# Quantised cross attention: one preparation block, and half of the units' probabilities turned by DMA

**Trace summary.** The page is one execution under the profiler, slowest core; times in us unless marked ns, Lnnn a source line. Parts: engine busy times, 40 slices in busy tenths (PEclk is TensorE's granted clock), DMA queues, the critical chain, the costliest instruction groups (busy, mean ns, idle before and its releaser), DMA issues. The chain is left out here.

```text
span 2232.0 us, 25765 instructions
## 1 busy us (share of the span) xinstructions
PE 1867.5 (84%) x8925; PEld 1087.0 (49%) x8926; DVE 1219.6 (55%) x2196; ACT 828.3 (37%) x1445; POOL 375.3 (17%) x384
## 2 busy tenths in 40 slices
PE   6899599853747676659999879999887999999998
PEld 4566246542312222535555543456555555655555
DVE  3457522466549998589999745435643222222223
ACT  3257211235246563258888621125421111111111
POOL 0100202010109996500000011120140000000000
PEclk9999699976878999855555589998997999999999
DMA  1100000110000000100000000000003323233320
GB/s 75 61 1 2 20 0 22 50 43 1 26 0 1 0 1 1 68 1 1 1 1 1 1 29 0 0 1 1 1 11 98 88 83 98 82 93 88 84 81 19
DMA packets 25005, 68.94 MB, mean 31 GB/s; under 512 B 3456, under 2 KB 10880, under 8 KB 23488
## 3 DMA queue, kind: packets, MB, share of 16 engines
q1 hardware_dynamic: 24896, 67.55, 9.8%
HBM read 66.23 MB, written 1.31 MB: 30 GB/s over the span
## 5 line engine op out<-in xcount | busy, mean ns | idle before, releaser
L2344 PE MATMUL psum<-XT,l3f_wgu 128*128 128x512 f32 x768 | 337.4, 592 | 0.0
L2386 DVE TENSOR_TENSOR l3f_h<-l3f_silu,psum 128x512 f32<-128x512 f32 x96 | 66.0, 688 | 363.4 <-ACT l3f_silu L2370 363.4
L2344 PEld LDWEIGHTS psum<-XT,l3f_wgu 128*128 128x128 f32 x768 | 145.9, 190 | 163.8 <-issue 161.4
L424 POOL TENSOR_TENSOR rstd<-var,minus_half 128x1 f32<-128x1 f32 x104 | 66.3, 637 | 906.5 <-DVE var L395 906.5
L2370 ACT ACTIVATE l3f_silu<-psum 128x512 f32<-128x512 f32 x96 | 57.3, 597 | 431.0 <-PE psum L2344 431.0
L2335 PE MATMUL psum<-l3f_wd,l3f_h 128*128 128x256 f32 x784 | 177.1, 379 | 0.0
L1627 POOL TENSOR_TENSOR l_drive<-l_area,l_xpad 128x512 f32<-128x512 f32 x128 | 158.5, 1270 | 90.4 <-ACT l_xpad L1645 90.4
L1930 ACT ACTIVATE l2x_rings<-psum,l2x_mx,l2x_q_s 128x1024 f32<-128x1024 f32 x128 | 154.2, 1205 | 47.5 <-DVE l2x_mx L1888 46.1
L2335 PEld LDWEIGHTS psum<-l3f_wd,l3f_h 128*128 128x128 f32 x784 | 149.0, 190 | 40.7 <-issue 23.0
L1601 PE MATMUL psum<-l_drive,consts 128*128 128x512 f32 x256 | 136.1, 635 | 37.8 <-DVE l_drive L1692 37.8
L1886 DVE TENSOR_REDUCE l2x_mx<-psum 128x1 f32<-128x1024 f32 x128 | 156.0, 1218 | 10.1 <-PE psum L1853 8.5
(11 more groups left out here) (440 smaller groups left out, 3059.4 us busy)
## 6 DMA issues: line engine op xcount, KB each, us to landing
l3f_wgu<-in_expert_gu SPq DMA_DIRECT2D x48, 256.0 KB, 2.6
l3f_c_all<-token_weights SPq DMA_DIRECT2D x32, 384.0 KB, 4.2
l3f_c_all<-token_weights SPq DMA_DIRECT2D x32, 256.0 KB, 4.5
l3f_wd<-in_expert_down SPq DMA_DIRECT2D x48, 128.0 KB, 2.5
l3f_c_all<-token_weights SPq DMA_DIRECT2D x32, 128.0 KB, 4.3
arena<-in_pack SPq DMA_DIRECT2D x1, 3660.0 KB, 12.4
arena<-in_pack SPq DMA_DIRECT2D x1, 3277.0 KB, 10.3
arena<-in_pack SPq DMA_DIRECT2D x1, 2688.0 KB, 9.9
```

Of the source, the lines that this page charges most:

```text
L2344: last = nc.tensor.matmul(k.bank(2 * half + n), wgu[:, slot, c, n * P:(n + 1) * P], k.XT[:, c, half * HALF:(half + 1) * HALF], start=c == ...
```

**Starting point.**

| what | value |
|---|---|
| device time, three runs | 2238.48 us median (2233.66 to 2270.75) |
| profiled execution, its own time | 2233.78 us |
| its span | 2232.0 us |
| mean granted TensorE clock over the span | 0.861 |
| TensorE matmul busy | 1867.5 us (84%) |
| VectorE busy | 1219.6 us (55%) |
| ScalarE busy | 828.3 us (37%) |
| GpSimd busy | 375.3 us (17%) |

**Reference program.**

```python
def _L2_xattn_ref(x, cond, Wq, bq, Wkv, bkv, Wp, bp):     # x, cond: 4 x 256 rows of 256, one sequence of 1024
    def _fq_sym(x, axis):
        s = jnp.maximum(jnp.max(jnp.abs(x), axis=axis, keepdims=True) / 127.0, 1e-08)
        return jnp.clip(jnp.round(x / s), -127.0, 127.0) * s
    def _fq_unsigned(x, axis):
        s = jnp.maximum(jnp.max(x, axis=axis, keepdims=True) / 255.0, 1e-08)
        return jnp.clip(jnp.round(x / s), 0.0, 255.0) * s
    q = (x @ Wq + bq).reshape(1, 1024, 16, 16)            # 16 heads of 16
    kv = (cond @ Wkv + bkv).reshape(1, -1, 2, 16, 16)
    k, v = kv[:, :, 0], kv[:, :, 1]
    q, k, v = (heads first, q scaled by 16 ** -0.5)
    q, k, v = _fq_sym(q, axis=-1), _fq_sym(k, axis=-1), _fq_sym(v, axis=2)
    attn = jax.nn.softmax(jnp.einsum('bhqd,bhkd->bhqk', q, k), axis=-1)
    out = jnp.einsum('bhqk,bhkd->bhqd', _fq_unsigned(attn, axis=-1), v)
    return out (rows again, heads joined) @ Wp + bp
```

**Change tried.** The four blocks of the preparation become one. Its order is keys, queries, values, and it works in halves of four tiles. ScalarE copies all the projections out of their banks and makes the three bf16 parts of k, VectorE subtracts them; the padding alone is cleared, by VectorE; q's factor goes into its scales, and its three equal parts are written by one rounding instruction; GpSimd scales v; ScalarE and VectorE alternate in copying the turned banks. In the loop the factor 255 goes into the exponential's bias as log 255. Rounding adds and subtracts a large constant and writes bf16. Even units are turned by TensorE into one bank and copied by ScalarE; odd units are turned by a DMA that SyncE issues, 256 KB each, from SBUF to SBUF. The scores have three pairs of banks, the outputs one bank, and the product with the values follows seven units after the scores (before: four). The bias step of even units stays on VectorE, behind the rounding of an earlier unit; that of odd units moves to ScalarE.

Removed lines that the kernel before shows are cut to their first.

```diff
@@ -28,6 +29,7 @@
+LOG_255 = math.log(255.0)
@@ -1718,16 +1720,6 @@
         layernorm_in(k, "l2_out", rows_out(wout, yT, D, chunks), times=2.0)
 
-def fake_quantised(k, dve, x, groups, size, m, inv, t):
...
 def l2_xattn(k, w):
 
@@ -1741,7 +1733,6 @@
     groups = TILES * heads
     wq, wk, wv, wp = (w(n, DC) for n in ("wq", "wk", "wv", "wp"))
     bq, bk, bv, bp = (w(n) for n in ("bq", "bk", "bv", "bp"))
-    F16 = mybir.dt.float16
     with ExitStack() as ctx:
         q, kk = k.sb(ctx, "l2x_q", [P, TILES, D]), k.sb(ctx, "l2x_k", [P, TILES, D])
         vT = k.sb(ctx, "l2x_vT", [P, DC, T])
@@ -1752,193 +1743,300 @@
         vTi, v = k.sb(ctx, "l2x_vTi", [P, DC, T], BF16), k.sb(ctx, "l2x_v", [P, TILES, D], BF16)
         mx, sums = k.sb(ctx, "l2x_mx", [P, 4, 2]), k.sb(ctx, "l2x_sums", [P, 2, heads])
 
-        rings = k.sb(ctx, "l2x_rings", [P, 6 * T])
+        rings = k.sb(ctx, "l2x_rings", [P, 5 * T])
         e = rings[:, :3 * T].rearrange("p (n t) -> p n t", n=3)
-        e16 = rings[:, 3 * T:9 * T // 2].bitcast(F16).rearrange("p (n t) -> p n t", n=3)
-        pT = rings[:, 9 * T // 2:].bitcast(BF16).rearrange("p (n c t) -> p n c t", n=3, c=TILES)
+        whole = rings[:, 3 * T:5 * T].bitcast(BF16).rearrange("p (n t) -> p n t", n=4)
+        pT = q_stack[:, :, :, :].rearrange("p i h s -> p (i h s)")[:, :6 * T].rearrange("p (m n c t) -> p m n c t",
+                                                                                       m=2, n=3, c=TILES)
         k_stack = rings[:, :TILES * heads * slot // 2].bitcast(BF16).rearrange("p (i h s) -> p i h s", i=TILES, h=heads)
-        o, oT, f16_id = q, vT, k.sb(ctx, "l2x_id", [P, P], F16)
...
+        o, oT = q, vT
+
+        of_tiles = lambda t, half: t[:, 4 * half:4 * half + 4, :].rearrange("p i (h d) -> p (i h) d", d=hd)
+        of_groups = lambda t, half: t[:, half * groups // 2:(half + 1) * groups // 2]
+        spread = lambda t, half: of_groups(t, half).unsqueeze(2).broadcast_to([P, groups // 2, hd])
+        k_part = lambda n, half: (k_stack[:, 4 * half:4 * half + 4, :, n * hd:(n + 1) * hd]
+                                  .rearrange("p i h d -> p (i h) d"))
+        pad = lambda stack: stack[:, :, :, 3 * hd:].rearrange("p i h d -> p (i h) d")
+        thrice = lambda x: x.unsqueeze(2).broadcast_to([P, groups // 2, 3, hd])
+        q_parts = lambda half: (q_stack[:, 4 * half:4 * half + 4, :, :3 * hd]
+                                .rearrange("p i h (n d) -> p (i h) n d", d=hd))
+
+        turns, n_groups = 20, 38
+        on_act = lambda g: g < turns or g % 2 == 0
+        acts = lambda g: sum(on_act(n) for n in range(g + 1))
+        names = ("filled", "copied_by_act", "copied_by_dve", "biased", "pads_cleared", "k_scaled", "k_split",
+                 "k_rest", "q_rounded", "v_scale", "v_scaled", "v_rounded")
+        (filled, copied_by_act, copied_by_dve, biased, pads_cleared, k_scaled, k_split, k_rest, q_rounded, v_scale,
+         v_scaled, v_rounded) = (k.sem("l2x_" + n) for n in names)
+
+        def wait_for_copied(eng, g):
+            if on_act(g):
+                eng.wait_ge(copied_by_act, acts(g))
+            else:
+                eng.wait_ge(copied_by_dve, g + 1 - acts(g))
+
+        with nc.Block("l2x_prepare") as block:
+            @block.tensor
+            def _(pe):
+                def rows_of(g, xT, w_):
+                    for c in range(DC):
+                        last = nc.tensor.matmul(k.bank(g % 8)[:, :D], xT[:, c, g % 8 * P:(g % 8 + 1) * P], w_[:, c, :],
+                                                start=c == 0, stop=c == DC - 1, skip_group_check=True)
+                    last.then_inc(filled, 1)
+
+                def turn(g, i, rows, at):
+                    return nc.tensor.matmul(k.bank(g % 8).bitcast(BF16)[:, at:at + P], rows, k.identity_bf[:, :],
+                                            start=True, stop=True, is_transpose=True, skip_group_check=True)
+
+                for g in range(16):
+                    if g >= 8:
+                        wait_for_copied(pe, g - 8)
+                    rows_of(g, k.ctxT if g < 8 else k.XT, wk if g < 8 else wq)
+                for g in range(16, 20):
+                    wait_for_copied(pe, g - 8)
+                    m, cols = half_of(g - 16)
+                    for c in range(DC):
+                        last = nc.tensor.matmul(k.bank(g % 8), wv[:, c, m * P:(m + 1) * P], k.ctxT[:, c, cols],
+                                                start=c == 0, stop=c == DC - 1, skip_group_check=True)
+                    last.then_inc(filled, 1)
+                pe.wait_ge(k_split, 6)
+                pe.wait_ge(pads_cleared, 2)
+                for g in range(20, 28):
+                    wait_for_copied(pe, g - 8)
+                    h = 2 * (g - 20)
+                    for i in range(TILES):
+                        last = turn(g, i, k_stack[:, i, h:h + 2, :].rearrange("p h s -> p (h s)"), i * P)
+                    last.then_inc(filled, 1)
+                pe.wait_ge(q_rounded, 2)
+                for g in range(28, 36):
+                    wait_for_copied(pe, g - 8)
+                    h = 2 * (g - 28)
+                    for i in range(TILES):
+                        last = turn(g, i, q_stack[:, i, h:h + 2, :].rearrange("p h s -> p (h s)"), i * P)
+                    last.then_inc(filled, 1)
+                pe.wait_ge(v_rounded, 1)
+                for g in range(36, 38):
+                    wait_for_copied(pe, g - 8)
+                    for i in range(4):
+                        for c in range(DC):
+                            tile = 4 * (g - 36) + i
+                            last = turn(g, i, vTi[:, c, tile * P:(tile + 1) * P], (2 * i + c) * P)
+                    last.then_inc(filled, 1)
+
+            def evacuate(eng, g):
+                eng.wait_ge(filled, g + 1)
+                bank = k.bank(g % 8)
+                if g < 16:
+                    return copy(nc, True, (kk if g < 8 else q)[:, g % 8, :], bank[:, :D])
+                if g < 20:
+                    c, cols = half_of(g - 16)
+                    return plus(nc, True, vT[:, c, cols], bank, bv[:, c:c + 1])
+                if g < 28:
+                    return copy(nc, on_act(g), kT[:, g - 20, :], bank.bitcast(BF16))
+                if g < 36:
+                    return copy(nc, on_act(g), qT[:, g - 28, :], bank.bitcast(BF16))
+                rows = v[:, 4 * (g - 36):4 * (g - 36) + 4, :].rearrange("p i d -> p (i d)")
+                return copy(nc, on_act(g), rows, bank.bitcast(BF16))
+
+            @block.scalar
+            def _(act):
+                def split(n, half):
+
+                    if n == 0:
+                        act.wait_ge(k_scaled, half + 1)
+                    else:
+                        act.wait_ge(k_rest, 2 * n - 2 + half + 1)
+                    nc.scalar.activation(k_part(n, half), of_tiles(kk, half), ACT.Copy).then_inc(k_split, 1)
+
+                def evacuate_next(first, last):
+                    for g in range(first, last):
+                        evacuate(act, g).then_inc(copied_by_act, 1)
+
+                evacuate_next(0, 12)
+                split(0, 0)
+                evacuate_next(12, 16)
+                split(0, 1)
+                evacuate_next(16, 17)
+                split(1, 0)
+                split(1, 1)
+                evacuate_next(17, 18)
+                split(2, 0)
+                split(2, 1)
+                evacuate_next(18, 20)
+                for g in range(20, n_groups, 2):
+                    evacuate(act, g).then_inc(copied_by_act, 1)
+
+            @block.gpsimd
+            def _(pool):
+                for g in range(16):
+                    pool.wait_ge(copied_by_act, g + 1)
+                    rows = (kk if g < 8 else q)[:, g % 8, :]
+                    nc.gpsimd.tensor_tensor(rows, rows, bk if g < 8 else bq, ALU.add).then_inc(biased, 1)
+                pool.wait_ge(v_scale, 1)
+                nc.gpsimd.tensor_tensor(vT[:, :, :], vT[:, :, :], v_inv[:, :].unsqueeze(2).broadcast_to([P, DC, T]),
+                                        ALU.mult).then_inc(v_scaled, 1)
+
             @block.vector
             def _(dve):
-                nc.vector.tensor_copy(f16_id[:, :], k.identity[:, :])
...
+                def scales(x, m, inv_, factor):
+
+                    k.link(dve, "dve_step", nc.vector.tensor_reduce(m, x, AX.X, ALU.max, apply_absolute_value=True))
+                    k.link(dve, "dve_step", nc.vector.tensor_scalar(m, m, factor / 127, 1e-8, ALU.mult, ALU.max))
+                    ins = nc.vector.reciprocal(inv_, m)
+                    if factor != 1.0:
+                        k.link(dve, "dve_step", ins)
+                        ins = nc.vector.tensor_scalar(inv_, inv_, factor, None, ALU.mult)
+                    return ins
+
+                nc.vector.memset(pad(k_stack), 0.0).then_inc(pads_cleared, 1)
```

(182 more changed lines are left out.)

39 lines of the change are left out of this document (removed).

**Forecast.** It took VectorE to bound the loop at about 2.05 us a unit; 2234 less 27 for the loop and 33 for the preparation gave 2174, put at 2177 us, between 2152 and 2225.

**Effect.** New time over old: 0.966, so faster.

The changed kernel takes 2156.91 us (median of ten) against 2236.4 us before: a ratio of 0.966, 95% interval 0.962 to 0.970. The prediction was 2177 us, in a range of 2152 to 2225.

What follows compares the result with a forecast made beforehand.

Steps and rivals of the forecast that it cites:

- 27 for the loop: Loop of 128 units: falls from about 2.27 to about 2.05 us a unit and gives back about 27 us.
- 33 for the preparation: Preparation before the loop: falls from 79 us to about 46 us and gives back 33 us.
- VectorE's work as the new pace: Loop: VectorE's reduction of 1.22, rounding of 0.68, half a bias step and some waiting make about 2.05 us a unit.
- three more units of drain: End of the loop: the longer lag adds three more units of drain to the loop's 262 us.
- the block at 46 us: New preparation in one block: ends after the last turned banks, about 46 us in all.
- VectorE's work, put at 33 us: New preparation: some twelve passes' worth of arithmetic and nine bank copies on VectorE, about 33 us, starting some 7 us in.
- the four blocks of before at 79 us: Old preparation: starts near 898 us and ends at 977, 79 us in four blocks, one engine at a time.
- The feared transfer: Loop: at 6 us per 256 KB transposing DMA, odd units hold it to 3.0 us a unit, about 2290 us; slower 0.12.

**Why the prediction was right, and which of its terms were mis-sized.**

The main cause of the measured gain (2236.4 to 2156.91 us) is the loop over the 128 units: it fell from 2.279 to 1.827 us a unit, 57.4 us. The preparation gave 23.0 us. The forecast of 2177 us had both causes, with the sizes the other way round: 27 for the loop and 33 for the preparation. The loop's gain was put 30 us too low and the preparation's 10 us too high, and these two misses partly cancel. With the loop at its measured 57.4 us and the preparation still at 33, the sum would have been 2144 us, below the range of 2152 to 2225. That the measured time lies inside it, near its lower end, is in part luck.

**What let the loop go faster: the right changes, but they need each other.** The prediction named the copies taken off VectorE and ScalarE, the bias steps given to ScalarE, the halved transposes and a third pair of score banks, took VectorE's work as the new pace, and priced neither the banks nor the transposes. The runs show how these depend on each other. With the DMA kept and the scores on two pairs of banks the kernel took 2215.71 us; with three pairs and all units turned by TensorE through the one bank that is left, 2231.52 us; with neither (new preparation, old loop) 2215.54 us. So neither gained anything without the other. With both, and every bias step on VectorE directly behind its maximum, it took 2176.95 us, 38.6 less than with neither; the bias steps' new place brought the other 20.0.

Four limits stood close together, at 2.1 to 2.4 us a unit:

- TensorE's own starts: 2.13 us a unit with every transpose at a granted clock of 0.50 (2.217 on the mean in a run that turned all units by TensorE and left out half of each copy).
- VectorE's own starts: 1.24 + 0.13 + 0.60 us for maximum, bias step and rounding in the kernel before, and 0.15 for a copy of 0.60 in every fourth unit, 2.12 in all and about 2.17 with the tile ends.
- The pairs of score banks, which are free for new scores only when the exponential has read the old ones: 2.20 us a unit through two pairs in the new order, 2.295 with the tile ends.
- The one turned bank, filled by eight transposes and emptied by a copy: 2.22 us undisturbed, 2.41 on the mean.

The DMA takes half of the transposes from the first limit, the copy from the second, and every other unit from the fourth. The third pair, which has its banks only because turned blocks and outputs gave one each, loosens the third. In the kernel before, the scores waited only 2.9 us in all for a pair of banks, so that the two engines' own work is what is left to hold its loop. That is argued from the trace: the share of each limit in its 2.279 us was not measured apart. Nor was any run made with the products four units behind the scores and three pairs, or with the new order of the bias steps in the old loop.

**What paces the changed loop: right engine, mis-sized.** The prediction said that VectorE paces it, at 2.05 us a unit from the durations of its instructions. VectorE it is: it is busy in 69.93 of 70 us, and when each bias step was put back behind its maximum, which adds to VectorE and takes from ScalarE, the kernel took 2176.95 us instead of 2156.91. But the durations of one engine overlap. In the changed kernel's timeline:

```profile
1061.66 0.68 DVE L1989 TENSOR_SCALAR l2x_rings<-l2x_rings 128x1024 bf16<-128x1024 f32 x1
...
1062.26 0.20 DVE L1993 TENSOR_SCALAR l2x_mx<-l2x_mx,l2x_q_s 128x1 f32<-128x1 f32 x1
1062.39 1.21 DVE L1979 TENSOR_REDUCE l2x_mx<-psum 128x1 f32<-128x1024 f32 x1
...
1063.52 0.68 DVE L1989 TENSOR_SCALAR l2x_rings<-l2x_rings 128x1024 bf16<-128x1024 f32 x1
```

From start to start a reduction takes 1.13 us and not 1.21, a rounding 0.60 and not 0.68, a bias step 0.13 and not 0.20, as long as the next instruction does not need the result. That is 1.13 + 0.60 + 0.07 = 1.80 us a unit, and the two instructions that scale a tile's rows at its end add 0.03, with almost no wait. The longer lag of seven units was put at three more units of drain, about 6 us; the way from the last exponential to the end grew by 1.8 us. A bias step directly behind its maximum does need the result: the same reduction then holds its engine for 1.24 us in the timeline of the kernel before.

```profile
1098.82 1.21 DVE L1886 TENSOR_REDUCE l2x_mx<-psum 128x1 f32<-128x1024 f32 x1
...
1100.06 0.21 DVE L1888 TENSOR_SCALAR l2x_mx<-l2x_mx,l2x_q_s 128x1 f32<-128x1 f32 x1
1100.19 0.68 DVE L1896 TENSOR_SCALAR l2x_rings<-l2x_rings 128x1024 f16<-128x1024 f32 x1
...
1100.79 1.22 DVE L1886 TENSOR_REDUCE l2x_mx<-psum 128x1 f32<-128x1024 f32 x1
```

**The preparation: its new length came out right, its old one wrong.** The prediction put the block at 46 us, and it takes 46.1. Its parts fit less well: VectorE's work, put at 33 us with some 6 us of turned banks behind it, runs for 39.1 us (915.4 to 954.5), and the first scores follow 0.3 us later. It put the four blocks of before at 79 us and they took 69.1, because it guessed the start of the sublayer at 898 us from the stretch that held most of GpSimd's work, while that start is at 906.3 (the first row below). That is the 10 us by which the preparation was put too high. The mechanism shows in the two timelines of GpSimd and VectorE. Before:

```profile
906.29 6.92 POOL L1776 MEMSET l2x_q_stack<- 128x8192 bf16 x1 [2.39 <-POOLq L2455]
913.16 6.93 POOL L1777 MEMSET l2x_rings<- 128x8192 bf16 x1
920.04 5.51 POOL L1781 TENSOR_TENSOR l2x_q<-l2x_q,arena 128x256 f32<-128x256 f32 x8
925.51 5.50 POOL L1781 TENSOR_TENSOR l2x_k<-l2x_k,arena 128x256 f32<-128x256 f32 x8
```

The two clearings go first, then the additions of the biases until 931.0 us, and the barrier behind them lets VectorE round only from 931.3 us, 25.0 us into the sublayer. After, it starts on the first half of the keys at 915.39 us, 6.7 in, and has hardly a gap up to the first scores at 954.8:

```profile
915.39 1.22 DVE L1884 TENSOR_REDUCE l2x_k_s<-l2x_k 128x64 f32<-128x1024 f32 x1 [4.40 <-POOL l2x_k L1875]
```

So VectorE starts 18.3 us earlier, and its work until the first scores is 4.7 us shorter. That this wait for GpSimd carries most of the 23.0 us is read from the timelines; no run put the two clearings back alone.

**The feared transfer: it did not come to that.** The way to a slower kernel was a transposing DMA of 6 us. It takes 3.1 us from issue to landing (3.0 to 3.6), one in 3.6 us, and TensorE waited for it once in the whole loop, for at most 0.4 us:

```profile
L2039 SPq DMA_TRANSPOSE l2x_q_stack<-l2x_rings x64: 1231/1232/2202, 961.6 to 1190.9; - x64
...
who waited for it (us, times):
  PEld psum L1968: 0.4, 1
  PE psum L1968: 0.3, 1
DMA to landing us min/median/max: 3.0/3.1/3.6
```

The Trainium skill, page "DMA: Bandwidth & Descriptors", section "Latency and other measured facts", has 261 GB/s for a DMA transpose with a non-contiguous middle dimension; by that the estimate for 256 KB would be 1.0 us. Whether this transfer is of that kind no run here shows. This trace shows 256 KB in 3.1 us of latency, fixed costs included, so 85 GB/s for one transfer alone.

**What to carry to other kernels.**

Where several resources of a pipelined loop sit within some ten per cent of each other, count each limit by itself (each engine's work, the round trip through each group of buffers and through each single bank), because lifting one of them alone can give nothing, as it did here. Count also what a freed buffer is taken from. Take an engine's pace from the spacing of starts in the timeline and not from the sum of durations, and put an independent instruction between a result and its user. Do not judge a DMA that turns data by the copy alone that it saves: leaving out half of every copy, with all units turned by TensorE, shortened the loop by 24.4 us (305.9 to 281.5), where the DMA for half of the units, with the copies and the TensorE starts that it saves, brought it to 232.0.

**What the runs showed of the hardware that was not expected.**

GpSimd's bias addition of 128x256 slowed from 726 ns to 1201 ns for the queries when VectorE worked on SBUF at the same time, and VectorE's instructions slowed too. Two groups of GpSimd, of the kernel before and of the changed one, and three VectorE instructions of the changed one:

```profile
L1781 POOL TENSOR_TENSOR l2x_q<-l2x_q,arena 128x256 f32<-128x256 f32 x8 | 5.5, 726 | 0.0
```

```profile
L1875 POOL TENSOR_TENSOR l2x_q<-l2x_q,arena 128x256 f32<-128x256 f32 x8 | 9.4, 1201 | 0.0
```

```profile
919.07 1.10 DVE L1899 TENSOR_SCALAR l2x_k<-l2x_k 128x1024 f32<-128x1024 f32 x1
920.20 1.63 DVE L1900 TENSOR_TENSOR l2x_k<-l2x_k,l2x_k_s 128x1024 f32<-128x1024 f32 x1
...
935.72 1.22 DVE L1910 TENSOR_TENSOR l2x_q<-l2x_q,l2x_inv 128x1024 f32<-128x1024 f32 x1
```

A product of two SBUF operands took 1.63 us beside GpSimd's additions and 1.22 us once they had ended. The rounding, with one operand, took 1.10 us beside them, where one of twice the size took 1.23 us in the kernel before. A reduction with one operand, beside the additions, kept its 1.22 us, and they kept their 0.72. The Trainium skill, page "GPSIMD Engine Reference", section "1. Specifications", states that GpSimd shares its SBUF interfaces with VectorE and meets contention with VectorE instructions that run "in a 2-port perf mode or with two SBUF inputs"; this trace agrees for the two inputs, with the numbers above, and the rounding's 1.10 us fits the first case, though no run here shows in which mode it ran.

TensorE's granted clock stayed at 0.50 in every loop that was run, whether it was busy in 67 of 70 us (three pairs, half by DMA) or in 54 (two pairs).
